# DMA transposes from SyncE in place of identity matmuls and ScalarE evictions for the normalised tokens of parts 4 to 15

## The diff under test

The 48 groups of four 128x128 identity matmuls (`transpose7`) and their 48 ScalarE evictions (`evict_t7`) go. In their place SyncE issues one DMA transpose for each of parts 4 to 15, from `xnb` (128 x 2048 bf16, 512 KB) to the part's columns of `xn`, at step `ln_step(ti) + 28`, in the queue of its other transfers. Two semaphores `d_xt` tell of their landing: the norm two parts later waits for one before it overwrites `xnb`, and TensorE waits for both at the first unit of tiles 1 to 3. The counts on `a_p7` and `p_7` drop by 48.

```
--- before.py
+++ after.py
@@ -150,8 +150,7 @@
 
 
 L_0 = 44
-TR_0 = 32
-TR_D = 7
+XT_0 = 28
 L_D = 29
 
 
@@ -186,8 +185,7 @@
 PROJ_T = table(LAST, proj_step, PROJ_AT)
 ZC_T = table(LAST, lambda t: base(t) + D_EXP + 8, range(NG))
 LN_T = table(LAST, lambda ti: ln_step(ti) + 14, range(4, 16))
-TR_T = table(LAST, lambda v: ln_step(v // 4) + TR_0 + TR_D * (v % 4), range(16, 64))
-TRE_T = table(LAST, lambda v: ln_step(v // 4) + TR_0 + 2 + TR_D * (v % 4), range(16, 64))
+XT_T = table(LAST, lambda ti: ln_step(ti) + XT_0, range(4, 16))
 Q_0 = 4
 Q_RATE = 1.25
 Q_STEP = [int(Q_0 + x / Q_RATE) for x in range(N_X)]
@@ -295,6 +293,7 @@
         d_x = [sem(f"d_x{i}") for i in range(6)]
         d_w = [sem(f"d_w{i}") for i in range(2)]
         d_wd = [sem(f"d_wd{i}") for i in range(NRING)]
+        d_xt = [sem(f"d_xt{i}") for i in range(2)]
         d_fst = [sem(f"d_fst{i}") for i in range(2)]
         d_v = sem("d_v")
         d_st = [sem(f"d_st{i}") for i in range(4)]
@@ -375,6 +374,12 @@
                 r = ti if ti < 4 else 4 + ti % 2
                 e.dma_start(out=x_room(ti), in_=x_tm[ti * 128:(ti + 1) * 128, :]).then_inc(d_x[r], 16)
 
+            def transpose_x(ti):
+                e.wait_ge(a_ln, 4 * (ti + 1))
+                dst = xn[:, ti // 4 * 8192:(ti // 4 + 1) * 8192].rearrange("p (c n) -> p c n", c=16)
+                e.dma_start_transpose(out=dst[:, :, ti % 4 * 128:(ti % 4 + 1) * 128],
+                                      in_=xnb[ti % 2]).then_inc(d_xt[ti % 2], 16)
+
             def spill(f):
                 tt = f // 12
                 room = f % 4 if tt == 0 else f % 2
@@ -382,7 +387,7 @@
                     e.wait_ge(a_q, 2 * (f + 1))
                     e.wait_ge(v_q, 2 * (f + 1))
                 else:
-                    e.wait_ge(a_p7, 48 + 4 * (f - 11))
+                    e.wait_ge(a_p7, 4 * (f - 11))
                 o = f % 12 * 256
                 e.dma_start(out=qkv_d[tt * 8:tt * 8 + 8, :, o:o + 256].rearrange("s p f -> p s f"),
                             in_=stage[room].rearrange("p (s f) -> p s f", s=8)).then_inc(d_st[room], 16)
@@ -501,6 +506,8 @@
                         load_x(ti + 2)
                 if c == 12 and 2 <= u < NU + 2 and u % 2 == 0:
                     store_fuse(u // 2 - 1)
+                for ti in XT_T[S]:
+                    transpose_x(ti)
                 for X in CHE_T[S]:
                     if X % 4 == 3:
                         spill(X // 4)
@@ -560,8 +567,10 @@
                              scale=-0.5)._wait_ge(a_ln, 4 * ti + 1).then_inc(a_ln, 1)
                 e.activation(nb[:, b:b + 1], nmean[:, b:b + 1], AF.Identity,
                              scale=rstd[:, b:b + 1])._wait_ge(a_ln, 4 * ti + 2).then_inc(a_ln, 1)
-                if ti >= 2:
+                if 2 <= ti < 6:
                     e.wait_ge(p_t, 4 * (ti - 1))
+                if ti >= 6:
+                    e.wait_ge(d_xt[b], 16 * (ti // 2 - 2))
                 if ti == 4:
                     e.wait_ge(d_st[0], st_count(0, 11))
                     e.wait_ge(d_st[1], st_count(1, 11))
@@ -586,14 +595,6 @@
                 e.activation(dst, pb[4 + x % 4][:, 0:512].rearrange("p (s n) -> p s n", s=8), AF.Identity,
                              bias=bias_c[:, x:x + 1],
                              scale=0.125 if 16 <= x < 32 else 1.0)._wait_ge(p_q, x + 1).then_inc(a_q, 1)
-
-            def evict_t7(v, k):
-                ti, f = v // 4, v % 4
-                o = ti // 4 * 8192 + f * 4 * TT
-                dst = xn[:, o:o + 4 * TT].rearrange("p (c n) -> p c n", c=4)
-                e.activation(dst[:, :, (ti % 4) * 128:(ti % 4 + 1) * 128],
-                             p7(k)[:, 0:512].rearrange("p (c n) -> p c n", c=4),
-                             AF.Copy)._wait_ge(p_7, k + 1).then_inc(a_p7, 1)
 
             def evict_q7(X, k):
                 x, f = X % N_X, X // 4
@@ -701,9 +702,6 @@
                         z_half(t)
                 for ti in LN_T[S]:
                     norm(ti)
-                for v in TRE_T[S]:
-                    evict_t7(v, k7)
-                    k7 += 1
                 for X in CHE_T[S]:
                     evict_q7(X, k7)
                     k7 += 1
@@ -996,20 +994,6 @@
                                      ident[:, :], start=True, stop=True)
                     o.then_inc(p_t, 1)
 
-            def transpose7(v, k):
-                ti, f = v // 4, v % 4
-                if f == 0:
-                    e.wait_ge(a_ln, 4 * (ti + 1))
-                if k >= N7:
-                    e.wait_ge(a_p7, k - N7 + 1)
-                for li in range(4):
-                    c = 4 * f + li
-                    o = e.matmul(p7(k)[:, li * 128:(li + 1) * 128], xnb[ti % 2][:, c * 128:(c + 1) * 128],
-                                 ident[:, :], start=True, stop=True)
-                    if li == 2:
-                        o.then_inc(p_t, 1)
-                o.then_inc(p_7, 1)
-
             def qkv_chunk(x):
                 e.wait_ge((a_q, v_q)[x % 2], x // 2 - 1) if x >= 4 else e.wait_ge((a_xt, v_xt)[x % 2], 8)
                 c = x % 16
@@ -1020,6 +1004,8 @@
                 tt, x = X // N_X, X % N_X
                 if k >= N7:
                     e.wait_ge(a_p7, k - N7 + 1)
+                else:
+                    e.wait_ge(v_q, 24)
                 c = x % 16
                 e.matmul(p7(k)[:, 0:512], wqkv_b[:, x * 128:(x + 1) * 128],
                          xn[:, tt * 8192 + c * TT:tt * 8192 + (c + 1) * TT], start=True, stop=True).then_inc(p_7, 1)
@@ -1044,7 +1030,8 @@
                     e.wait_ge(a_xt, 8)
                     e.wait_ge(v_xt, 8)
                 if m == 0 and tt:
-                    e.wait_ge(a_p7, 16 * tt)
+                    e.wait_ge(d_xt[0], 32 * tt)
+                    e.wait_ge(d_xt[1], 32 * tt)
                 if u >= 2:
                     e.wait_ge(a_cp, 2 * (u - 1))
 
@@ -1123,11 +1110,6 @@
                         down_start(b)
                     down(b, c % 8 * 2)
                     down(b, c % 8 * 2 + 1)
-                for v in TR_T[S]:
-                    if k7 == 0:
-                        e.wait_ge(v_q, 24)
-                    transpose7(v, k7)
-                    k7 += 1
                 for X in CH_T[S]:
                     qkv_chunk7(X, k7)
                     k7 += 1
@@ -1159,7 +1141,7 @@
             def load_wd(b):
                 jg, q, jj = b // 16 % 4, b // 4 % 4, b % 4
                 if b < 3:
-                    e.wait_ge(p_7, 48 + 3 * N_X)
+                    e.wait_ge(p_7, 3 * N_X)
                 elif b < 7:
                     e.wait_ge(p_ffn, NU - 1 if b < 5 else NU)
                 else:
```

More of the change, by code:

```diff
@@ L588, in evict_q @@
                              scale=0.125 if 16 <= x < 32 else 1.0)._wait_ge(p_q, x + 1).then_inc(a_q, 1)
[L590 to L596, removed]
             def evict_q7(X, k):
@@ L997, in transpose @@
                     o.then_inc(p_t, 1)
[L999 to L1011, removed]
             def qkv_chunk(x):
@@ L1125, in tensor_engine @@
                     down(b, c % 8 * 2 + 1)
[L1126 to L1130, removed]
                 for X in CH_T[S]:
```

## What the kernel has to compute

```
xn = layernorm(x)                                  # x: 4 x 4096 tokens, width 2048, float32
# attention inside each token: 32 channels of 64
qkv = einsum('nlck,cki->nlci', xn as 32 x 64, Wqkv) + bqkv
scores = einsum('nlcd,nled->nldce', q, k) / 8      # 32 x 32 for each token and each of 64 positions
ctx = einsum('nldcm,nlcd->nldm', softmax(scores), v)
s = einsum('nlck,ko->nlco', ctx transposed, Wout) + bout
# feed-forward with int8 weights, 2048 -> 8192 -> 2048
fuse = silu((xn @ w_gate) * s_gate) * ((xn @ w_up) * s_up)
g = silu((fuse @ w_down) * s_down)
out = x + s * g
```

## Baseline

| what | value |
|---|---|
| time, median of 2 runs | 3069.8 us (3069.44 to 3070.16) |
| the profiled execution's own time | 3073.25 us |
| its span on the slowest core (core 3) | 3071.7 us; cores 3035.6 to 3071.7 us |
| PE busy | 2944.9 us (96%) |
| DVE busy | 2701.1 us (88%) |
| ACT busy | 2154.3 us (70%) |
| POOL busy | 418.9 us (14%) |
| mean granted TensorE clock, by core | 0.989 to 0.993 |

### Profiler output for the unedited kernel

How to read it: one execution, slowest core, us unless ns; L and a number is a source line. 1 busy time by engine, 2 the same in 40 slices (tenths; PEclk the granted TensorE clock), 3 DMA queues, 4 the chain that set the end, 5 groups by cost and what they waited for, 6 DMA issues and landing times.

```text
span 3071.7 us, 41228 instructions; the slowest of 8 cores (3035.6 to 3071.7 us)
## 1 busy us (share of the span) xinstructions
PE 2944.9 (96%) x14784; PEld 1333.6 (43%) x14784; DVE 2701.1 (88%) x2594; ACT 2154.3 (70%) x2129; POOL 418.9 (14%) x620
## 2 busy tenths in 40 slices
PE   5899999999999999999999999999999999898998
PEld 2344444444444444444444444444444444343443
DVE  4799999999899999999999999999997998897922
ACT  4788988888888888888888888874454544354421
POOL 0011111001010101010111111012221222121220
PEclk9999999999999999999999999999999999999999
DMA  8667785545454555544445445479899999889775
GB/s 227 223 202 237 215 225 159 149 114 150 119 140 130 144 137 144 130 125 113 113 111 131 108 126 126 114 237 253 244 284 290 240 266 315 218 239 312 213 211 196
DMA packets 229480, 570.63 MB, mean 186 GB/s; under 512 B 18208, under 2 KB 110368, under 8 KB 212256
## 3 DMA queue, kind: packets, MB, share of 16 engines
q0 software_dynamic: 88416, 374.92, 46.4%
q1 hardware_dynamic: 140144, 192.97, 19.8%
q10 hardware_dynamic: 720, 0.10, 0.0%
HBM read 231.34 MB, written 83.89 MB: 103 GB/s over the span
## 4 chain that ended last, share of the span: by engine, by line
PE 69%; DMA 11%; DVE 9%; issue 6%; ACT 5%; SPq 1%; DVEq 0%; POOL 0%; ACTq 0%; POOLq 0%
PE pb L1031 23%; PE pb L1033 22%; PE pb L1067 18%; DMA y_fm<-fin 3%; PE pb L1101 3%; DMA fin<-s_d 3%; DVE E_b L898 3%; DMA E_b<-E_b 2%; ACT E_b L654 2%; DVE E_b L831 2%; PE pb L1081 1%; DVE z L852 1%; PE pb L1024 1%; DMA wring<-wgu_pk 1%; DVE z L858 1%
## 5 line engine op out<-in xcount | busy, mean ns | idle before, releaser
L1031 PE MATMUL pb<-xn,wring 128*128 128x512 bf16 x4096 | 1561.2, 381 | 11.2 <-DMA wring<-wgu_pk 9.0
L1033 PE MATMUL pb<-xn,wring 128*128 128x512 bf16 x4096 | 1559.5, 381 | 0.0
L654 ACT ACTIVATE E_b<-E_b 128x4096 bf16<-128x4096 bf16 x256 | 924.6, 3612 | 77.1 <-DVE E_b L840 76.6
L831 DVE TENSOR_TENSOR E_b<-qkv 128x4096 bf16<-128x4096 bf16 x256 | 585.2, 2286 | 53.3 <-PE pb L1101 52.9
L1031 PEld LDWEIGHTS pb<-xn,wring 128*128 128x128 bf16 x4096 | 402.1, 98 | 504.3 <-issue 64.1
L1033 PEld LDWEIGHTS pb<-xn,wring 128*128 128x128 bf16 x4096 | 402.3, 98 | 448.6 <-issue 7.6
L898 DVE TENSOR_TENSOR E_b<-E_b,u_b 128x4096 bf16<-128x4096 bf16 x256 | 585.1, 2286 | 0.1
L840 DVE TENSOR_TENSOR E_b<-E_b,smax 128x4096 bf16<-128x4096 bf16 x256 | 585.1, 2286 | 0.1
L1067 PE MATMUL pb<-xn,wring 128*128 128x512 bf16 x2320 | 522.8, 382 | 0.0
L1067 PE MATMUL pb<-xn,wqkv_b 128*128 128x512 bf16 x1776 | 402.7, 382 | 5.6 <-ACT gs L630 4.1
L1183 POOL DMA_DIRECT2D E_b<-E_b x256 | 225.9, 883 | 1266.2 <-DVE E_b L898 1191.8
(11 more groups left out here) (67 smaller groups left out, 1675.7 us busy)
## 6 DMA issues: line engine op xcount, KB each, us to landing
E_b<-E_b POOLq DMA_DIRECT2D x256, 512.0 KB, 5.7
wring<-wgu_pk POOLq DMA_DIRECT2D x100, 1024.0 KB, 5.5
wring<-wd_pk POOLq DMA_DIRECT2D x145, 512.0 KB, 6.5
wqkv_b<-wd_pk POOLq DMA_DIRECT2D x111, 512.0 KB, 6.0
fuse_d<-gs SPq DMA_DIRECT2D x128, 256.0 KB, 2.2
xn<-fuse_d SPq DMA_DIRECT2D x16, 2048.0 KB, 12.6
qkv_d<-fin SPq DMA_DIRECT2D x48, 512.0 KB, 3.8
qkv<-qkv_d SPq DMA_DIRECT2D x64, 256.0 KB, 6.1
```

What stands on the lines that cost most here:

```text
L654: e.activation(ev, ev, AF.Exp)._wait_ge(v_msub, t + 1).then_inc(a_exp, 1)
L831: e.tensor_tensor(ev, q4, k4, ALU.mult).then_inc(v_S, 1)
L1031: e.matmul(pb[2 * (u % 2)][:, 0:TT], wring[:, w + c * 128:w + (c + 1) * 128], rv, start=(c == 0), stop=(c == CH - 1))
L1033: o = e.matmul(pb[2 * (u % 2) + 1][:, 0:TT], wring[:, w + (CH + c) * 128:w + (CH + c + 1) * 128], rv, start=(c == 0), stop=(c == CH - 1))
```

## Expected

From 80 to 400 us TensorE and VectorE were taken as nearly tied, VectorE's idle time limiting the gain: 3069.8 - 25 + 8, about 3053 us, with 3025 to 3112 in 8 of 10 cases.

## Measured

New time over old: 1.0049, so close to no change.

The changed kernel took 3084.16 us (median of 19 runs) against 3069.8 us before (18 runs): the ratio is 1.0049, 95% interval 1.0032 to 1.0066. It is slower by 10 to 20 us, about 15. The forecast was a gain of 17 us. In some executions of every kernel the cores of one half of the chip run at a lower granted clock and some per cent slower; ratios here, and differences worked out from them, leave these out.

What follows compares the result with a forecast made beforehand.

Steps and rivals of the forecast that it cites:

- What TensorE sheds: Parts 4 to 15, about 80 to 400 us: 19.1 us of identity matmuls and 25.8 us idle before them, together 44.9 us.
- How much of it reaches the end: From 80 to 400 us: VectorE's idle time limits the gain to about 25 us; TensorE's remaining saving becomes waits for VectorE.
- The cost of twelve DMA transposes: While parts 4 to 15 are prepared: twelve added 512 KB transposes, priced by no row, give back 8 us.
- late landings and slower neighbours: What the 8 us taken back stood for, with DMA engines 66 to 76% busy and SyncE's stores queued behind transposes.
- the spare steps: Before a tile's first unit: some 30 steps between transpose and reader, roughly 15 us, hiding a transpose within about 10 us.
- The strongest way to the other side: Before tiles' first units: transposes of some 20 us delay norms and exponentials, about 3120 us; slower by over 2%: 0.13.

## Review

### Why the prediction was wrong

It forecast 3053 us, 17 us less; measured were 15 us more. The main cause of the slowdown: transposing by DMA, beside the other traffic of the first 400 us, holds the shared DMA engines, so that the slowest weight block of each core lands after 19.2 to 37.6 us in place of 9.3 to 11.2, and TensorE waits for them 26.7 to 50.2 us a core in place of 5.4 to 9.0. With plain copies of the same bytes in the same place of the same queue the kernel took 0.9957 of the time before; with the transposes 1.0049. The harm is uneven over the cores, and the slowest core sets the time: the first of the later QKV matmuls, near 377 us before, came on the median core at 359.4 us with no transfer and at 380.9 us with the transposes, on the latest core at 363.0 and 400.8 us.

- **What TensorE sheds (19.1 us of matmuls and 25.8 us of idle time before them): right in kind.** Both groups of rows went, but TensorE's busy time over the whole run fell by 6.4 to 18.7 us on the six cores whose matmul records are whole.
- **How much of it reaches the end (about 25 us, since VectorE, nearly tied, would make TensorE wait for the rest): near in size, by luck, and wrong in what holds the rest.** With neither matmuls nor DMA transposes the kernel took 0.9930 (0.9913 to 0.9946) of the time, 21.5 us less. VectorE did fill up, from 287.1 to 298.3 us of the 320 us from 80 on, but TensorE waited for it only 1.0 to 2.9 us a core. What the forecast did not name are the weight loads: TensorE, with its own work shorter, waited for them 17.7 to 21.0 us a core in place of 5.4 to 9.0, and 3.7 to 5.1 us for one of ScalarE's evictions. A like part of the changed kernel's 26.7 to 50.2 us may be put down to the shorter work, and the rest to the transposes; no run parts the two within that kernel.
- **The cost of twelve DMA transposes (8 us): the step that failed.** It measured 1.2% (1.0049 less 0.9930), about 37 us, with an error of some 7 us either way; 21.5 us off and 37 us back give the 15 us more. The forecast named late landings and slower neighbours, but took the eight from no row and did not say which neighbour TensorE would wait for. The trace of the kernel before said that the DMA engines were already 66 to 76% busy there, that the gate weights come through those engines in 1 MB blocks, and that 9.0 us of TensorE's idle time already ended with such a block. The transposes' own landings, for which the forecast counted the spare steps, held up no engine in the lists of waits; the late weight blocks did.
- **Of these 37 us, about 8 are bytes and small pieces, about 28 the transposing.** The plain copies cost 0.27% over no transfer (the two intervals overlap), the transposes 0.92% over the copies. A transpose need not be slow: the fastest landed in 3.8 us, the fastest copy in 4.1. Among others, transposes landed after 11 to 13 us in the median of a core and 49.3 us at most, copies after 16.7 us at most. The Trainium skill says, in Advanced Engine Details and Errata, section X-Bar Transpose (TRN2), that transposing DMAs are as fast as regular ones on this chip; the fastest landings agree, the crowded ones do not: from 80 to 400 us twelve transposes added 5.5 us each to the busy time of the 16 engines and twelve copies 2.7 us each.
- **The order in SyncE's queue makes most of it.** A later part's load of x (1 MB) waits for the same norm as the transpose, and stands ahead of it in the queue. In 64 of the 96 cases on the eight cores it went out 0.4 to 5.3 us ahead, and the transpose's issue then held SyncE for 5.4 to 26.4 us, in the other 32 for 1.7 to 5.0 us. With each transpose but the last two held until that load had landed, and nothing else changed, the kernel took 0.9965 (0.9951 to 0.9979) of the time before: 26 of the 37 us were gone; the slowest weight block then took 10.4 to 13.1 us on all cores but one. The mean wait for weights fell from 38.0 to 24.1 us a core, still above the 19.2 us with no transfer.
- **The strongest way to the other side (a transpose of 20 us or more, late rooms for the norms, 3120 us): half right.** A landing of 25 to 49 us did occur on every core, but the norms did not wait for a free room in any list of waits, and the harm came through the weights. With the weight blocks of that stretch cut to an eighth the waits for weights fell to 3.2 to 10.0 us, the transposes still took up to 27.6 us to land, and TensorE waited 7.9 to 21.6 us a core for the attention's DMA adds instead.
- **The granted clock adds to it.** From 80 to 400 us it was 0.97 before (slowest core) and 0.91 after; in the 20 us in which TensorE stood still it was 0.53, near the lower of the two levels (1.2 of 2.4 GHz), and 0.88 in the next 20. It follows the waits in time, and no run separates its share.

Why a transpose takes the engines so much longer when it meets other transfers stays open: the runs show that it does, and that spacing it from the load ahead helps. Not tried were one transpose in flight at a time, and a transpose from another queue; so whether two of them are needed for a pile-up, and what the long hold of SyncE's queue costs by itself, stays open too.

### What to carry to other kernels

Moving a small job from a busy engine to the DMA engines is a trade against everything that they carry, so read which loads have the least spare in that stretch (here one 1 MB weight block per unit) and how busy the DMA engines are before pricing the new transfer by its own landing. When it must go there, look at what stands just ahead of it in the same queue: one wait that let a 1 MB load land first turned a loss of 15 us into a gain of 11. Read all cores, since a pile-up hits some and not others, and the slowest core is the metric.

### What the runs showed of the hardware

- A DMA transpose of 512 KB lands in 3.8 us at best, like a plain copy of the same pieces (4.1 us), but in 25 to 49 us in a pile-up; in one such stretch of 35 us (236 to 271) the transfers of two queues took 28 to 43 us and the engines moved 126 GB/s in the mean, where the kernel before moved 241 GB/s.
- The issue of a transpose holds SyncE: 1.7 to 5.0 us when the last load of x was issued 10 us or more before it or there was none, 5.4 to 26.4 us when it was issued up to 5.3 us before; a plain copy held it for 0.6 to 1.5 us. Later stores and loads of that queue go out only afterwards.
- The damage is uneven: one program with one kind of input on 8 cores reached the same step at 371.9 to 400.8 us, where the kernel before had a spread of 5.6 us (373.9 to 379.5).
